# A graph attention layer: part of the mask addition on TensorE, preparation of x spread over the steps, epsilon for two tiles

### What is the reference?

```python
# x: (8, 1024, 128) float32; adj: (8, 1024, 1024) int32, each entry 0 or 1 (1 with probability 1/64)
def layer(h, adj, a_0, a_1, a_2, a_3):
    # e_k = leaky_relu of the products of h * a_k with h, slope 0.2
    scores = where(adj == 1, e_0, -9e15)      # kinds 2 to 4 do not occur in this adj
    alpha = softmax(scores, axis=-1)
    return einsum('bij,bjd->bid', alpha, h)
out = layernorm(x + layer(x, adj, a_0, a_1, a_2, a_3), axis=-1, eps=1e-5)
```

### What was edited?

Of the mask's 1024 columns, 128 are now added to the edge products by a matmul with the identity on TensorE, ahead of the third product; POOL adds the other 896 to the slope part. The four steps of the preparation of a batch (high part, remainder, scaled high part, scaled remainder) get a step each from a table. The second batch is transposed by TensorE from x and no longer loaded as small squares and turned by VectorE. At the start, the first tile's products are ordered by halves of the columns and tiles 0 to 3 wait for other signals, with filling matmuls between. The gather's output alternates between the halves of one PSUM bank, and one VectorE instruction makes the epsilon parts of two tiles.

```diff
--- before.py
+++ after.py
@@ -27,18 +27,18 @@
 MAX_LIMIT = 1e15
 VAR_LIMIT = 1e30
 WARM_UP = 7
-WARM_GAP = 7
+WARM_GAP = 6
 ADJ_SLOTS = 6
 MASK_SLOTS = 6
 X_SLOTS = 3
 ROW_SLOTS = 3
 Q = 4
 Y_SLOTS = 3 * Q
-PREP_FIRST = (0, 3)
 SQUARE = 32
-PREP_SECOND = (-2, 1)
-PREP = (-3, 1)
-PE_MASKED = 0
+PREP_FIRST = {"high": (0, 2), "rest": (1, 3), "scaled": (1, 3), "scaled_rest": (2, 4)}
+PREP = {"turn": (-3, 2), "high": (-2, 2), "rest": (-1, 3), "scaled": (0, 3), "scaled_rest": (1, 4)}
+PE_MASKED = 128
+PLACE = 256
 PLAIN = 3
 
 
@@ -351,9 +351,9 @@
 
         def load_squares(sp, b):
 
-            if b >= 3:
-
-                sp.wait_ge(turned_ready, 2 * (b - 2))
+            if b >= 4:
+
+                sp.wait_ge(turned_ready, 2 * (b - 3))
             for a in range(D // SQUARE):
                 rows = slice(a * SQUARE, (a + 1) * SQUARE)
                 sp.dma_start(x_squares[rows, b % 2, :].rearrange("r (m c) -> r m c", c=SQUARE),
@@ -376,22 +376,32 @@
                 last = pe.transpose(prep_place(h)[:, s * P:(s + 1) * P], x_raw[:, 0, Q * h + s, 0:D], ident[:, :])
             last.then_inc(prepT_ready, 1)
 
-        def prep_step(h):
-
-            b, k = h // 2, h % 2
-            return T * (b - 1) + (PREP_FIRST, PREP_SECOND, PREP)[min(b, 3) - 1][k]
+        def prep_step(stage, h):
+
+            return T * (h // 2 - 1) + (PREP_FIRST if h < 4 else PREP)[stage][h % 2]
+
+        def prepare_transposes(pe, h):
+
+            wait_x(pe, 1)
+            pe.wait_ge(hT_ready, h)
+            for s in range(Q):
+                last = pe.transpose(ps_prep[:, s * P:(s + 1) * P], x_raw[:, 1, Q * (h % 2) + s, 0:D], ident[:, :])
+            last.then_inc(prepT_ready, 1)
 
         def turn_squares(dve, h):
 
             b, half = h // 2, slice(h % 2 * BANK, (h % 2 + 1) * BANK)
-            dve.wait_ge(squares_loaded[b % 2], 64 * ((b + 1) // 2))
+            dve.wait_ge(squares_loaded[b % 2], 64 * (b // 2))
             dve.wait_ge(hT_ready, h)
             dve.transpose(ps_prep[:, :], x_squares[:, b % 2, half]).then_inc(turned_ready, 1)
 
         def prepare_high(act, h):
 
             b, half = h // 2, slice(h % 2 * BANK, (h % 2 + 1) * BANK)
-            act.wait_ge(turned_ready, h - 1)
+            if b == 1:
+                act.wait_ge(prepT_ready, h + 1)
+            else:
+                act.wait_ge(turned_ready, h - 3)
             if b >= 2:
 
                 act.wait_ge(edges_ready, T * (b - 1))
@@ -499,7 +509,9 @@
             b, t = g // T, g % T
             z = ps_edge[:, g % 2, :]
             if g == 0:
-                pe.wait_ge(first_tile_ready, 1)
+                pe.wait_ge(first_rest_ready, 1)
+            elif g < Q:
+                pe.wait_ge(first_rest_ready, 2)
             else:
                 pe.wait_ge(hT_ready, 2 * b + 2)
             if g >= 2:
@@ -521,12 +533,24 @@
                     last = pe.matmul(z[:, c:end], ident_bf[:, :], mask[:, g % MASK_SLOTS, c:end], start=False, stop=stop)
                 return last
 
+            if g == 0:
+
+                for c in range(0, N, BANK):
+                    if c == BANK:
+                        pe.wait_ge(first_tile_ready, 1)
+                    for kind, m in ((2, 0), (2, 1), (3, 0)):
+                        pe.matmul(z[:, c:c + BANK], hT[:, b % 2, kind, rows], hT[:, b % 2, m, c:c + BANK],
+                                  start=(kind == 2 and m == 0), stop=False)
+                last = mask_part(True)
+                last.then_inc(edges_ready, 1)
+                return
             product(2, 0, True, False)
             product(2, 1, False, False)
             if covered == N:
                 product(3, 0, False, False)
                 last = mask_part(True)
             else:
+                mask_part(False)
                 last = product(3, 0, False, True)
             last.then_inc(edges_ready, 1)
 
@@ -615,7 +639,8 @@
 
         def gather_place(g):
 
-            return ps_prep if g in (G - 3, G - 1) else ps_out
+            half = slice(g % 2 * PLACE, (g % 2 + 1) * PLACE)
+            return ps_prep[:, half] if g == G - 2 else ps_out[:, half]
 
         def gather(pe, g):
 
@@ -628,12 +653,15 @@
             place = gather_place(g)
             if g < G - 2:
                 pe.wait_ge(lo_ready, 2 * g + 2)
-            if g >= G - 2:
-
-                pe.wait_ge(eps_ready, g - 1)
-            elif g >= 1 and g != G - 3:
-
-                pe.wait_ge(eps_ready, g)
+            if g in range(2, G - 2, 2):
+
+                pe.wait_ge(eps_ready, g // 2)
+            if g in range(1, G - 2, 2):
+
+                pe.wait_ge(y_ready, g)
+            if g == G - 1:
+
+                pe.wait_ge(eps_ready, G // 2 - 1)
             for j in range(T):
                 if g >= G - 2 and j % Q == 0:
 
@@ -668,7 +696,15 @@
             dve.wait_ge(stats_ready, g + 1)
             dve.bn_aggr(mean_var[:, g % Y_SLOTS, :], stats[:, g % Y_SLOTS, :]).then_inc(moments_ready, 1)
 
-        def eps_parts(dve, g):
+        def eps_pair(dve, g):
+
+            r = g % Y_SLOTS
+            dve.wait_ge(y_ready, g + 2)
+            dve.scalar_tensor_tensor(eps_part[:, r:r + 2], y[:, r:r + 2, D], EPS,
+                                     ps_out[:, :].rearrange("p (k c) -> p k c", c=PLACE)[:, :, D],
+                                     op0=ALU.mult, op1=ALU.mult).then_inc(eps_ready, 1)
+
+        def last_eps(dve, g):
 
             r = g % Y_SLOTS
             dve.wait_ge(y_ready, g + 1)
@@ -679,7 +715,7 @@
 
             rows = slice(g % Y_SLOTS, g % Y_SLOTS + count)
             eng.wait_ge(moments_ready, g + count)
-            eng.wait_ge(eps_ready, g + count)
+            eng.wait_ge(eps_ready, (g + count) // 2 if g + count <= G - 2 else g + count - G // 2 + 1)
             eng.tensor_tensor(variance[:, g:g + count], mean_var[:, rows, 1], eps_part[:, rows], ALU.add).then_inc(signal, 1)
 
         def inverse_std(pool, n, g, count):
@@ -731,10 +767,9 @@
             load_first_adj(sp, 1)
             for g in range(1, 4):
                 load_adj(sp, g)
-            load_squares(sp, 1)
+            load_x(sp, 1)
             for g in range(4, ADJ_SLOTS):
                 load_adj(sp, g)
-            load_x(sp, 1)
             load_x(sp, 2)
             for k in range(KINDS):
                 sp.dma_start(a_cols[:, k:k + 1], a_all[k]).then_inc(a_loaded, 16)
@@ -808,19 +843,27 @@
                     pe.matmul(ps_out[:, :], warm[:, 0:P], warm[:, :], start=True, stop=True)
             pe.wait_ge(warm_ready, 1)
             keep_warm(WARM_UP)
+            pe.matmul(ps_out[:, 0:2 * P], warm[:, 0:P], warm[:, 0:2 * P], start=True, stop=True)
             pe.wait_ge(ident_ready, 1)
-            for h in range(2):
-                first_transposes(pe, h)
+            first_transposes(pe, 0)
+            keep_warm(1)
+            first_transposes(pe, 1)
             keep_warm(WARM_GAP)
             pe.wait_ge(consts_ready, 1)
             edges(pe, 0)
             edges(pe, 1)
+            keep_warm(3)
             edges(pe, 2)
             transposes(pe, 0)
             pe.wait_ge(ones_ready, 1)
             for g in range(G):
+                for h in (2, 3):
+                    if g == prep_step("high", h):
+                        prepare_transposes(pe, h)
                 if g + 3 < G:
                     edges(pe, g + 3)
+                if g == 0:
+                    keep_warm(2)
                 if g + 1 < G - 2:
                     transposes(pe, g + 1)
                 elif g + 1 < G:
@@ -855,9 +898,9 @@
             exponentials(act, 1)
             for g in range(G):
                 for h in range(2, 2 * B):
-                    if g == prep_step(h):
+                    if g == prep_step("high", h):
                         prepare_high(act, h)
-                    if g == prep_step(h) + 1:
+                    if g == prep_step("scaled", h):
                         prepare_scaled(act, h)
                 if g + 3 < G:
                     slope(act, g + 3)
@@ -896,18 +939,18 @@
             dve.wait_ge(first_high_ready, 2)
             first_rest(dve, 0, BANK, N).then_inc(first_tile_ready, 1)
             dve.wait_ge(first_high_ready, 3)
-            first_rest(dve, 2, P, BANK)
+            first_rest(dve, 2, P, BANK).then_inc(first_rest_ready, 1)
             dve.wait_ge(first_high_ready, 4)
             first_rest(dve, 2, BANK, N).then_inc(hT_ready, 2)
             merge(dve, 0)
             merge(dve, 1)
             for g in range(G):
                 for h in range(2, 2 * B):
-                    if g == prep_step(h) + 1:
+                    if g == prep_step("rest", h):
                         prepare_rest(dve, h)
-                    if g == prep_step(h) + 2:
+                    if g == prep_step("scaled_rest", h):
                         prepare_scaled_rest(dve, h)
-                    if g == max(0, prep_step(h) - 1):
+                    if h >= 4 and g == prep_step("turn", h):
```

(7 more changed lines are left out.)

### What did one profiled run look like?

How to read it: one execution, slowest core, us unless ns; L and a number is a source line. 1 busy time by engine, 2 the same in 40 slices (tenths; PEclk the granted TensorE clock), 3 DMA queues, 4 the chain that set the end, 5 groups by cost and what they waited for, 6 DMA issues and landing times.

```text
span 249.8 us, 6852 instructions
## 1 busy us (share of the span) xinstructions
PE 238.6 (96%) x2464; PEld 182.9 (73%) x2464; DVE 228.9 (92%) x573; ACT 232.6 (93%) x291; POOL 221.5 (89%) x205
## 2 busy tenths in 40 slices
PE   6889999999999999999999999999999999999982
PEld 2357867777877788778777877787786788778781
DVE  0669999999999999999999999999999998898896
ACT  3799989999999999999999999999999999999893
POOL 2949789989999999999999999999999999999723
PEclk9999999999999999999999999999999999999997
DMA  6999899987499956999589984999569444910104
GB/s 186 290 276 291 180 311 333 216 197 228 128 237 218 282 178 206 195 184 343 173 200 238 237 254 142 239 190 284 182 197 247 172 130 169 217 39 1 45 3 127
DMA packets 70834, 49.74 MB, mean 199 GB/s; under 512 B 46096, under 2 KB 62480, under 8 KB 70800
## 3 DMA queue, kind: packets, MB, share of 16 engines
q1 hardware_dynamic: 69984, 48.71, 74.3%
q10 hardware_dynamic: 816, 0.59, 0.8%
HBM read 41.42 MB, written 4.19 MB: 183 GB/s over the span
## 4 chain that ended last, share of the span: by engine, by line
issue 31%; POOL 26%; PE 23%; ACT 10%; DMA 5%; DVE 3%; SPq 1%; POOLq 1%; ACTq 0%
POOL mask L482 13%; POOL sloped L494 9%; PE ps_edge L513 8%; PE ps_trans L571 7%; ACT probs L558 4%; PE ps_out L642 3%; ACT pT_hi L580 3%; PE ps_out L645 3%; PE ps_out L644 3%; DMA adj_in<-in_adj 2%; DMA x_pair<-hT 2%; POOL std_inv L692 2%; ACT sloped L536 1%; ACT y_out L710 1%; DVE neg_scores L548 1%
## 5 line engine op out<-in xcount | busy, mean ns | idle before, releaser
L494 POOL TENSOR_TENSOR sloped<-sloped,mask 128x1024 f32<-128x1024 f32 x60 | 128.1, 2136 | 6.8 <-ACT sloped L536 6.6
L513 PE MATMUL ps_edge<-hT 128*128 128x512 f16 x384 | 93.3, 379 | 0.8 <-DVE row_min L548 0.7
L642 PE MATMUL ps_out<-x_pair,pT_hi 128*128 128x129 f16 x496 | 87.1, 220 | 0.4 <-DMA x_pair<-hT 0.4
L645 PE MATMUL ps_out<-x_pair,pT_lo 128*128 128x129 f16 x496 | 87.0, 220 | 0.0
L644 PE MATMUL ps_out<-x_pair,pT_hi 128*128 128x128 f16 x496 | 87.0, 219 | 0.0
L588 DVE SCALAR_TENSOR_TENSOR pT_lo<-ps_trans,pT_hi 128x512 f16<-128x512 f32 x124 | 79.5, 681 | 5.9 <-ACT pT_hi L580 2.7
L548 DVE CUSTOM_DVE_ANT_0 neg_scores<-ps_edge,sloped 128x1024 f32<-128x1024 f32 x64 | 77.6, 1214 | 3.8 <-ACT sloped L536 2.0
L558 ACT ACTIVATE probs<-neg_scores,row_min 128x1024 f32<-128x1024 f32 x64 | 73.7, 1153 | 0.4 <-DVE row_min L548 0.2
L536 ACT ACTIVATE sloped<-ps_edge 128x1024 f32<-128x1024 f32 x64 | 65.7, 1027 | 6.6 <-PE ps_edge L513 4.0
L571 PEld LDWEIGHTS ps_trans<-ident,probs 128*128 128x128 f32 x496 | 56.0, 141 | 20.1 <-ACT probs L558 12.0
L482 POOL TENSOR_SCALAR mask<-adj_in 128x1024 bf16<-128x1024 int32 x63 | 65.8, 1044 | 3.5 <-DMA adj_in<-in_adj 3.5
(11 more groups left out here) (68 smaller groups left out, 125.3 us busy)
## 6 DMA issues: line engine op xcount, KB each, us to landing
adj_in<-in_adj SPq DMA_DIRECT2D x63, 512.0 KB, 4.2
out<-y_out SPq DMA_DIRECT2D x15, 256.0 KB, 4.3
x_squares<-in_x SPq DMA_DIRECT2D x28, 128.0 KB, 5.2
x_raw<-in_x SPq DMA_DIRECT2D x7, 512.0 KB, 6.0
x_raw<-in_x ACTq DMA_DIRECT2D x1, 256.0 KB, 3.6
x_raw<-in_x SPq DMA_DIRECT2D x1, 256.0 KB, 4.8
adj_in<-in_adj ACTq DMA_DIRECT2D x1, 256.0 KB, 4.6
adj_in<-in_adj SPq DMA_DIRECT2D x1, 256.0 KB, 4.9
```

The source lines that it names most:

```text
L494: pool.tensor_tensor(sloped[:, g % 2, c:N], sloped[:, g % 2, c:N], mask[:, g % MASK_SLOTS, c:N], ALU.add).then_inc(masked_ready, 1)
L513: last = pe.matmul(z[:, c:c + BANK], hT[:, b % 2, kind, rows], hT[:, b % 2, m, c:c + BANK], start=start, stop=stop)
L642: pe.matmul(place[:, 0:D + 1], pT_hi[:, g % 2, pj], x_pair[:, b % 2, j, D:2 * D + 1], start=(j == 0), stop=False)
L645: last = pe.matmul(place[:, 0:D + 1], pT_lo[:, g % 2, pj], x_pair[:, b % 2, j, D:2 * D + 1], start=False, stop=(j == T - 1))
```

### How long did it take before?

| what | value |
|---|---|
| time, median of 3 runs | 251.49 us (251.36 to 251.71) |
| profiled execution, own time | 251.6 us |
| its span, first to last instruction | 249.8 us |
| mean granted TensorE clock | 0.995 of full speed |
| PE busy | 238.6 us, 96% |
| DVE busy | 228.9 us, 92% |
| ACT busy | 232.6 us, 93% |
| POOL busy | 221.5 us, 89% |

### What was predicted before the run?

The prediction took TensorE, with least to spare of four nearly full engines, to bound the kernel. +0.5 us in the steady part and -2 us off the head make -1.5 us: 250.0 us, range 247.6 to 252.6.

### What happened to the run time?

Change in run time: -0.48%.

| | kernel before | changed kernel |
|---|---|---|
| median | 251.6 us (251.31 to 251.96, 6 runs) | 250.25 us (249.66 to 251.35, 6 runs) |
| ratio | 1 | 0.9952, 95% interval 0.9932 to 0.9973 |
| profiled execution, own time and span | 251.6 and 249.8 us | 251.35 and 249.6 us |

The account below looks back on a forecast made before the run.

Parts of the forecast that it names:

- the moved preparation: Steady part: with the shared epsilon, it was to change vector and scalar work by little; no separate size given.
- the length of a step: Steady part: 640 matmuls in 60 us, 38 a step, give 3.563 us; TensorE waits only about 0.04 us a step.
- The head: Start of the kernel: earlier first edge products and a load out of the masks' queue save an estimated 2 us.
- those 4.4 us: Placed at the start: POOL waits 4.4 us in seven pieces for the scalar engine's slopes.
- the mask's move: Steady part: an eighth of POOL's 2.13 us addition goes, 0.27 us a step; TensorE gets one 128-column matmul a step.
- the matmul's price: Steady part: one matmul of 128 columns costs TensorE 0.057 us a step, priced by the gather's 1.36 us over 24.
- TensorE's floor: Steady part: TensorE's gapless step grows from 3.52 to 3.577 us; over 58 steps 0.8 us more if present waits vanish.
- The relief of POOL: Steady part: POOL's addition of 2.13 us shrinks by an eighth, 0.27 us a step, which POOL's chain can use.
- the steady part: All steps after the start, four engines close to full: forecast to become 0.5 us slower in sum.

### Why the time came out near the forecast although its terms were wrong

The change took the time from 251.6 to 250.25 us, where 250.0 was forecast. The main cause is the moved preparation of the next batch's copies of x, which the forecast had passed over as worth little. It acts in two places. In two steps near the start of the kernel before, VectorE did two preparation operations (a scaled remainder of 0.75 us and a turn of the squares of 0.73 us) ahead of the split of the transposed probabilities, on which TensorE's next transposes wait; these steps took 4.20 and 4.19 us. When only the two turns were moved one step later in the kernel before, the steps fell to 3.75 and 3.65 us, and the median went from 251.56 to 251.09 us (ratio 0.9975, 0.9951 to 0.9999). The first of them kept another 0.23 us, as its edge products waited for that remainder itself; the change makes it a step earlier, and the step takes 3.58 us. In the middle, ScalarE had its preparation in neighbouring steps, fell behind TensorE there (3.73 and 3.80 us) and then ran out of work (3.60 us in place of 3.30 us). With the spread preparation and the mask entirely on POOL a batch of eight steps took 28.66 us at best and 28.77 us in the mean of five; with the old neighbouring steps put back into that kernel it took 28.86 us at best and 28.92 us in the mean, much as in the kernel before (28.85 and 28.97 us).

Point by point:

- The step that failed first is the length of a step. The forecast divided 60 us by the matmuls counted in the window over 38 and got 3.563 us, so that TensorE had only 0.04 us a step to spare. The starts of ScalarE's exponentials, one to a step, give 28.86 us for eight steps, 3.608 us. TensorE at 3.52 us had 0.09 us to spare: room for the 0.057 us matmul and for a gain besides. The quotient was off because the window's ends cut through steps of 38 matmuls; the 60 us before it hold 633 in place of 640, which gives 3.602 us.
- The moved preparation was to change the scalar and vector work by little. The work is the same; its place was worth 1.0 us in the two long steps (8.39 to 7.38 us in the changed kernel, of which the steps around them gave back 0.3 us) and 0.15 to 0.2 us in each middle batch of eight steps, 0.14 us with the mask's matmul beside it.
- The head was to give 2 us. It gave none: the first exponential starts at 12.77 us against 12.75 us, and tile 3's is 0.04 us earlier. POOL's long wait for a mask load went away, but POOL then waited for ScalarE's slopes, 8.9 us in place of 4.4 us in the first 60 us. Nor did those 4.4 us lie at the start: none of them falls in the first 14 us, and 2.3 us fall between 25 and 50 us, where the two long steps are.
- For the mask's move the matmul's price and TensorE's floor, the length of its step without a gap, came out: from 3.52 to 3.58 us. But the move is no gain. Alone in the kernel before it gave a ratio of 0.9991 (0.9961 to 1.0021), and with all mask columns back on POOL the changed kernel took 250.07 us, or 0.9909 of the kernel before. The relief of POOL by 128 columns is worth 2.06 us (250.07 to 248.01 us with those columns added by nobody), and the matmul costs about 2.2 us (248.01 to 250.25 us, medians of two comparisons).
- The floor shows where there is no preparation: the seven steps from tile 55 to tile 62 take 25.42 us against 25.25 us. The four steps ahead of them lost another 0.26 us (14.41 against 14.15 us), and two of them hold preparation in the changed kernel where one did before.

So +0.5 us in the steady part and -2 us in the head stand for what was, in the trace, -0.7 us from tile 3 to 11, -0.14 us for each of five middle batches without their waits for x, +0.4 us at the end and nothing in the head: -1.0 us. That the sum fits is chance. What is not settled is the rest, some 0.3 us of the measured 1.35 us: medians of different comparisons differ by that much, and single waits for the transposed copy of x, up to 1.2 us, come and go between executions.

### What carries over to other kernels?

When four engines are each busy for nearly the whole step, where the occasional work stands matters as much as how much there is: put no two side operations of one engine ahead of the work that the next engine waits for, and leave it a free step between them to catch up. Moving work from a full engine to another full engine trades one price for another; test it alone before crediting it. Take the length of a step from the starts of one instruction per step, not from counts in a window whose ends cut through steps.

### What did the runs show of the hardware?

The mask matmul of 128 columns between matmuls of 512 starts 0.05 us before its successor (150.74 to 150.79), and each 128 columns lengthen TensorE's step by 0.05 to 0.06 us (3.52, 3.58, 3.63 us with 0, 128, 256 columns), at a granted clock of 1.00, the upper of its two levels, from 200 to 235 us in all three kernels. Switching weights for so short a matmul shows no cost of its own here: six products of 512 columns take 1.29 us (151.03 to 152.32 in the kernel before), of which a quarter of one is 0.054 us.

The Trainium skill, page TensorE: Matmul & The Clock Gate, section Back-to-back issue gap, puts the gap of a single, isolated matmul of N columns at about N/2.4 + 2.5 ns at the higher clock, which gives an estimate of 56 ns for 128 columns. The trace agrees with 0.05 to 0.06 us. For a stream in which each matmul has its own weight load the same section of the Trainium skill has about 81 ns at 128 columns; the gather is such a stream, and its 24 matmuls of 128 or 129 columns take 1.36 us, 0.057 us each (153.19 to 154.55 in the kernel before), so that the measurement decides.
